# A third feed-forward that reads each expert's tokens by number, with plain weight transfers and its shared expert beside the final reads, and another ACT order in the last attention

## The chip, the core and the metric

The program runs on one core of one Trainium2 chip. The core has a matrix engine (PE, with its weight loads shown apart as PEld), a vector engine (DVE), a scalar engine (ACT), a general engine (POOL), and a sequencer that mainly issues transfers (SP). All sixteen DMA engines of the core serve the transfers that SP, ACT and POOL issue. The metric is the device time of one execution in microseconds (us); lower is better.

## The reference, cut to what matters

Four layers follow each other, each an attention over a context and a feed-forward; `x` holds 16 x 64 tokens of width 256. The change touches the third feed-forward, a mixture of 16 experts with a capacity, and the fourth attention.

```python
def _L2_ffn_ref(hidden_states, gate_w, w_gate, w_up, w_down, sw_gate, sw_up, sw_down):
    E, K, I = (16, 4, 176)
    CAP = 128
    scores = softmax(x @ gate_w.T)
    topk_w, topk_i = top_k(scores, K)
    topk_w = topk_w / (topk_w.sum(-1, keepdims=True) + 1e-20)
    ...                                   # rank of each (token, choice) inside its expert
    slot = where(rank < CAP, rank, CAP)   # later ones are dropped
    xg = xpad[buf]                        # 128 token rows for each expert
    gact = silu(einsum('ech,ehi->eci', xg, w_gate))
    mid = gact * einsum('ech,ehi->eci', xg, w_up)
    eout = einsum('eci,eih->ech', mid, w_down) * wbuf[..., None]
    y = zeros.at[buf.reshape(-1)].add(eout.reshape(-1, h))
    shared = silu(x @ sw_gate) * (x @ sw_up) @ sw_down
    return y + shared
```

The fourth attention (`_L3_xattn_ref`) projects normed, scaled and rounded tokens with weights that are scaled by input channel, over itself and over the context (8 key heads, 16 query heads in each), then rounds the output and projects it once more.

## The kernel before

The tokens lie as 8 tiles of 128 rows (`resid`, `norm`) and, after a layernorm, transposed as `xT` (two chunks of 128 channels by 1024 tokens). The program is a row of blocks. In a block each engine has its own list of instructions, and semaphores between them set the order; at the end of a block all engines meet, so no engine starts the next block before the last one, SP's issuing included, has finished this one.

The third feed-forward (`ffn2`) runs these blocks one after the other:

1. `clear_slots` (lines 1068 to 1083): SP writes 2 MB of zeros to `L2_slots` in memory, a table of 16 experts x 128 rows.
2. `FfnWeights` (lines 265 to 279): SP issues the first two chunks of the shared expert's weights (`wgu`, `wd`).
3. `meanwhile`: `fetch` of the last attention, two blocks that issue its constants and its first weights (`raw`, `kv`).
4. `layernorm`, which also clears the accumulator `acc` on POOL.
5. `router2` (line 566): PE computes logits, DVE the softmax, the four best of each token as ones in `oh`, and `mask`. PE then counts with a triangular matrix how many earlier tokens chose the same expert (`rank`). From that DVE makes `put` (the row of `L2_slots` to which a token goes, or a spare row), `get` (the row from which its result comes) and `weight`.
6. `ffn` with `beside=scatter` (lines 282 and 892): the shared expert on PE, ACT and DVE, in four chunks. Beside it POOL issues 32 indirect writes (8 tiles x 4 choices) of 128 rows each to `L2_slots`, waits for them, reads all 2 MB back as `xg`, issues four indirect weight reads, and waits for `xg`.
7. A block of 32 transposes turns `xg` into `xgT`.
8. The experts' loop: per expert eight products (`products_of`, line 989), silu on ACT, product on DVE, two output products (`output`, line 998), a copy to `xg`, a write of 128 KB to `L2_outs`. POOL fetches each next expert's weights (128 rows of 4864 bytes) with an indirect read, four buffers deep, when `output` has freed a buffer.
9. The final reads: POOL issues 32 indirect reads `back` from `L2_outs`, and DVE adds four weighted rows to `acc` for each tile (line 1063).
10. `add_gated` (line 398) adds `acc` to `resid`.

The fourth attention (`attn3`, line 1677) is one block of 36 steps written out by hand. Step `i` projects tile `i` in four parts (`project`, two banks in turn; the ring lets a part start when ACT has evacuated the part two places before), turns the normed parts of tile `i-1` (`turn`, three times), turns and multiplies the probabilities of tile `i-2`, and outputs tile `i-4`. DVE makes statistics, softmax and rounding; POOL normalises (`normalise`, line 2001) and makes the low parts of weights (`low_part`, line 1992). In 20 of the steps (`PREPARED`) ACT prepares a piece of weights for a later head group: it scales it by channel (`q`, `k`, `v` pieces, line 1944) and copies the high part (line 1948); in 7 steps (`TAKES`) DVE rounds half of the tokens for another projection, and ACT scales them into `xb` (line 1954). All this stands on ACT between the last evacuation of a step and the store of the turned keys `kT` (line 1906), for which the third `turn` waits.

## Time and profile before

| what | value |
|---|---|
| median of 3 runs | 1890.3 us (1888.55 to 1895.66) |
| the profiled execution | 1894.22 us, span 1892.5 us |
| PE busy, PEld busy | 1439.3 us (76%), 990.6 us (52%) |
| DVE, ACT, POOL busy | 1048.9 (55%), 717.4 (38%), 559.7 us (30%) |
| granted TensorE clock, mean | 0.843 |
| third feed-forward, first issue to the start of `add_gated` | 1018.2 to 1221.3 us |
| fourth attention, first statistics to the last output products | 1224 to 1680 us |

The span is the time from the first to the last instruction of the profiled execution; the device time is 1.7 us longer. Busy shares are averages over stages with different limits, so the prediction reads each stage by itself: what ran at which time, and which wait ended last there. The granted clock is given as a share of 2.4 GHz; 0.50 is 1.2 GHz.

### The profile page before, as it was taken

What the parts mean: (1) busy time and instruction counts of PE and PEld (TensorE: products, weight loads), DVE (VectorE), ACT (ScalarE), POOL (GpSimd) and SP (SyncE); (2) the same over time, 40 slices, a digit from 0 to 9 for tenths busy, and PEclk for the clock granted to TensorE, in tenths of its full rate; (3) what the DMA queues carried; (4) which work ended last, traced back from release to release, by engine and by line L of the source; (5) the groups of instructions that cost most, each with busy time, mean ns of one, the idle gap of its engine ahead of it and who ended that gap; (6) DMA issues with size and microseconds to landing.
All of it is one profiled execution on the core that took longest, in us unless ns stands there. A gap on an engine that the chain in (4) does not pass through costs nothing. (4 is left out here: it accounts for less than half of the span.)

```text
span 1892.5 us, 24449 instructions
## 1 busy us (share of the span) xinstructions
PE 1439.3 (76%) x7950; PEld 990.6 (52%) x7950; DVE 1048.9 (55%) x2542; ACT 717.4 (38%) x1387; POOL 559.7 (30%) x786
## 2 busy tenths in 40 slices
PE   4899983799997668557773767058899999958874
PEld 2666652455554544433331446036678778844773
DVE  3677646222223334778883422476999888844212
ACT  2454431111112211298883111046676767621100
POOL 1121110000000000111111433557889888812011
PEclk9899985899998789765555789567999999968997
DMA  4000000332330010089997236211110000014373
GB/s 190 1 0 0 0 0 22 100 96 79 97 83 15 1 59 25 0 148 186 180 179 167 68 138 205 79 34 34 56 34 24 23 24 2 1 59 180 116 251 118
DMA packets 184376, 145.48 MB, mean 77 GB/s; under 512 B 143356, under 2 KB 162652, under 8 KB 181980
## 3 DMA queue, kind: packets, MB, share of 16 engines
q1 hardware_dynamic: 172156, 92.16, 20.8%
q0 software_dynamic: 9328, 48.11, 7.3%
q10 hardware_dynamic: 2800, 4.06, 0.6%
q8 instruction: 48, 0.79, 0.2%
q14 instruction: 44, 0.36, 0.1%
HBM read 94.09 MB, written 14.55 MB: 57 GB/s over the span
## 5 line engine op out<-in xcount | busy, mean ns | idle before, releaser
L2001 POOL TENSOR_SCALAR qs<-qs,neg_mean,rstdh 128x128 f32<-128x128 f32 x384 | 218.2, 582 | 3.4
L237 POOL TENSOR_TENSOR rstd<-ve,mhalf 128x4 f32<-128x4 f32 x20 | 20.5, 1027 | 538.0 <-DVE ve L225 538.0
L824 PE MATMUL psum<-xT,wgu 128*128 128x512 f32 x384 | 175.0, 599 | 4.9 <-DMA wd<-in_L_dn 4.9
L2582 DVE TENSOR_REDUCE m<-psum 128x1 f32<-128x1024 f32 x128 | 151.7, 1221 | 30.7 <-PE psum L2506 28.8
L2552 ACT ACTIVATE pi<-psum,nb,sq 128x1024 uint16<-128x1024 f32 x128 | 153.2, 1201 | 23.4 <-POOL nb L2570 22.2
L177 PE MATMUL psum<-ident,norm 128*128 128x128 f32 x144 | 34.6, 427 | 159.4 <-ACT norm L252 139.3
L857 DVE TENSOR_TENSOR hT<-psum,silu 128x512 f32<-128x512 f32 x48 | 33.2, 692 | 186.6 <-ACT silu L847 186.6
L326 PE MATMUL psum<-xT,wgu 128*128 128x512 f32 (+1 forms) x224 | 104.3, 620 | 14.2 <-DVEq L358 14.2
L824 PEld LDWEIGHTS psum<-xT,wgu 128*128 128x128 f32 x384 | 73.8, 193 | 78.7 <-issue 70.9
L177 PEld LDWEIGHTS psum<-ident,norm 128*128 128x128 f32 x144 | 25.4, 214 | 169.0 <-ACT norm L252 147.6
L847 ACT ACTIVATE silu<-psum 128x512 f32<-128x512 f32 x48 | 28.7, 597 | 220.7 <-PE psum L824 220.7
L989 PE MATMUL psum<-xgT,w 128*128 (+3 forms) x736 | 89.6, 280 | 21.4 <-DMA w<-in_L_w,widx 17.8
L989 PEld LDWEIGHTS psum<-xgT,w 128*128 128x128 f32 (+1 forms) x736 | 85.0, 183 | 29.8 <-issue 29.3
L2506 PE MATMUL psum<-kT,qT 64*128 64x512 bf16 x256 | 76.4, 595 | 28.0 <-ACT pi L2552 25.0
L1997 POOL TENSOR_TENSOR rstdh<-veh,mhalf 128x12 f32<-128x12 f32 x32 | 73.6, 2300 | 72.1 <-DVE veh L2060 72.1
L1516 POOL TENSOR_TENSOR rstdh<-veh,mhalf 128x4 f32<-128x4 f32 x40 | 40.3, 1008 | 183.7 <-DVE veh L1425 183.7
L2570 POOL TENSOR_SCALAR nb<-m,less 128x1 f32<-128x1 f32 x128 | 34.2, 267 | 201.3 <-DVE m L2582 201.3
L835 PE MATMUL psum<-wd,hT 128*128 128x256 f32 x384 | 90.8, 379 | 0.4 <-DVE hT L862 0.4
L835 PEld LDWEIGHTS psum<-wd,hT 128*128 128x128 f32 x384 | 72.9, 190 | 30.7 <-issue 22.5
L2046 DVE BATCH_NORM_STATS2 st<-qs 128x6 f32<-128x128 f32 x384 | 80.2, 277 | 12.8 <-ACT qs L1897 12.8
L2516 PEld LDWEIGHTS psum<-v,pT 128*128 128x128 bf16 x1024 | 37.2, 105 | 88.7 <-DMA pT<-pi 71.6
L1814 PE MATMUL psum<-wq,xq 128*128 128x512 f32 x256 | 73.4, 432 | 11.7 <-DVE xq L2022 11.7
(341 smaller groups left out, 3178.5 us busy)
## 6 DMA issues: line engine op xcount, KB each, us to landing
wgu<-in_L_gu SPq DMA_DIRECT2D x30, 256.0 KB, 2.7
by_row<-L_comb SPq DMA_DIRECT2D x16, 384.0 KB, 4.4
by_row<-L_comb SPq DMA_DIRECT2D x16, 256.0 KB, 4.5
raw<-in_L_wproj SPq DMA_DIRECT2D x8, 512.0 KB, 3.7
L_outs<-xg SPq DMA_DIRECT2D x31, 128.0 KB, 1.7
wd<-in_L_dn SPq DMA_DIRECT2D x24, 128.0 KB, 2.5
L_wq<-in_L_wq SPq DMA_DIRECT2D x1, 2048.0 KB
L_wo<-in_L_wo ACTq DMA_DIRECT2D x1, 2048.0 KB
```

The source lines that it names most:

```text
L177: last = c.nc.tensor.transpose(c.psum[:, t // 2, k * 256 + t % 2 * P:k * 256 + t % 2 * P + P], src[:, t, k * P:(k + 1) * P], c.ident[:])
L326: last = nc.tensor.matmul(c.psum[0:f, 2 * half + u, :], wgu[:, b, k, u * f:(u + 1) * f], xT[:, k, half * HALF:(half + 1) * HALF], start=k ...
L824: last = nc.tensor.matmul(c.psum[:, 2 * half + side, :], wgu[:, u, k, side * P:(side + 1) * P], c.xT[:, k, half * HALF:(half + 1) * HALF], ...
L835: last = nc.tensor.matmul(c.psum[:, 4 + 2 * half + q // 2, q % 2 * HID:(q % 2 + 1) * HID], hT[:, half, q * P:(q + 1) * P], wd[:, u, :], st ...
L989: last = nc.tensor.matmul((ups if side else gates)(u)[:, n * P:(n + 1) * P], w[:, u, at:at + f], xgT[:, k, bass.ds(m * P, P)], start=k == ...
L1814: last = nc.tensor.matmul(ps[:, bank, :], xq[:, XQ[s], k, tile], w_[:, low, k, :], start=k == 0 and low == 0, stop=k == KC - 1 and low == 1)
L1997: chain.after(g.tensor_tensor(rstd[:, n % 2, :], ve[:, n % 2, :], mhalf[:], ALU.pow))
L2001: last = g.tensor_scalar(part, part, neg_mean[:, n % 2, col:col + 1], rstd[:, n % 2, col:col + 1], ALU.add, ALU.mult)
L2046: chain.add(g.bn_stats(st6[:, 4 * ((1, 2, 0)[j]) + h, :], qs[:, slot(n, (1, 2, 0)[j]), h * HD:(h + 1) * HD]))
L2506: last = nc.tensor.matmul(c.psum[:, 2 * ((i * H + h) % 3) + f, :], qT[rows, int(h % 2 != f), h // 2, i * P:(i + 1) * P], kT[rows, h, :], s ...
L2552: nc.scalar.activation(pi[:, h % RING2, :], c.psum[:, 2 * ((i * H + h) % 3):2 * ((i * H + h) % 3) + 2, :].rearrange("p b n -> p (b n)"), A ...
L2582: g.tensor_reduce(m[:, h:h + 1], c.psum[:, 2 * ((i * H + h) % 3):2 * ((i * H + h) % 3) + 2, :], XY, ALU.max).then_inc(max_ready, 1)
```

## The change

In the third feed-forward nothing is scattered any more. The normed rows are written to `L2_slots` as they are (1 MB, plain). The router computes for each expert the number of the token in each of its 128 places: `taken` marks, for each tile of tokens, at which place of which expert each token stands (DVE, eight comparisons of 128 x 2048), and 128 small matrix products with the tokens' numbers sum this to `token_of`. Then POOL issues one indirect read of 128 rows per expert. The experts' weights come by plain transfers from SP, eight buffers deep, two before the layernorm and six during the router. The turning of the rows moves into the experts' loop. The shared expert moves to the end, beside the final reads, where DVE adds two tiles of them after each chunk. `fetch` moves behind the experts. `clear_slots`, the scatter, the block of transposes and the indirect weight reads are gone; `put` and `widx` too.

In the last attention ACT's preparation is cut in two: the scaling stays before the store of `kT`, the high part of scaled pieces moves to the end of the step; `scale_x` moves to the end of the step before, with a second buffer `xb_odd`. On POOL the second of the first two low parts waits for the first rounding on DVE.

```diff
-def router2(c, weight, put, get, widx):
+def router2(c, weight, get, token_of, put_rows):
...
+            @block.sync
+            def _(sp):
+                put_rows(sp)
...
+                pe.wait_ge(numbers, 3)
+                for t in range(NT):
+                    pe.wait_ge(ones_ready, t + 1)
+                    for e in range(E):
+                        last = nc.tensor.matmul(c.psum[:, 2, 2 * e:2 * e + 2], taken[:, t, e, :], token[:, t, :],
+                                                start=t == 0 and e == 0, stop=t == NT - 1 and e == E - 1)
+                last.then_inc(token_ready, 1)
...
-                chain.after(v.tensor_copy(widx[:], tile_row[:]))
                 dve.wait_ge(rank_ready, 1)
                 rank = c.psum[:, 1, 0:NT * E].rearrange("p (t e) -> p t e", t=NT)
+                chain.after(v.tensor_scalar(ranked[:], rank, 254.0, 1.0, ALU.min, ALU.add))
+                chain.after(v.tensor_tensor(ranked[:], ranked[:], mask[:], ALU.mult))
+                dve.wait_ge(numbers, 3)
+                for t in range(NT):
+                    v.tensor_tensor(taken[:, t], place[:].unsqueeze(1).to_broadcast([P, E, P]),
+                                    bc(ranked[:, t, :], [P, E, P]), ALU.is_equal).then_inc(ones_ready, 1)
...
-                chain.after(v.tensor_tensor(slot_of[:], slot_of[:], spare[:], ALU.subtract))
-                chain.after(v.tensor_tensor(slot_of[:], slot_of[:], keep[:], ALU.mult))
-                chain.after(v.tensor_tensor(put[:], slot_of[:], spare[:], ALU.add))
+                dve.wait_ge(token_ready, 1)
+                chain.after(v.tensor_reduce(token_sum[:], c.psum[:, 2, 0:2 * E].rearrange("p (e n) -> p e n", n=2), X, ALU.add))
+                chain.after(v.tensor_copy(token_of[:], token_sum[:]))
...
+class Experts2:
+    COUNT, RING, F, CHUNKS = 16, 8, 88, 2
...
+    def load(self, c, sp, m):
+        b = m % self.RING
+        sp.dma_start(self.w[:, b, :], c.dram["L2_w"][m * P:(m + 1) * P, :]).then_inc(self.w_in[b], 16)
...
+def experts2(c, experts, rows_out, token_of, y_out):
...
+                pool.wait_ge(rows_out, 16)
+                for m in range(E):
+                    nc.gpsimd.indirect_dma_start(xg[:, m, :], None, d["L2_slots"][0:TOK, :],
+                                                 bass.IndirectOffsetOnAxis(ap=token_of[:, m:m + 1], axis=0)
+                                                 ).then_inc(x_in[m], 16)
...
+                for m in range(E + 2):
+                    if m < E:
+                        turn(m)
+                    if 0 <= m - 1 < E:
+                        products_of(m - 1)
+                    if 0 <= m - 2 < E:
+                        output(m - 2)
...
+                    sp.wait_ge(y_stored, m + 1)
+                    sp.dma_start(d["L2_outs"][m], xg[:, m, :]).then_inc(y_out, 16)
+                    if m + experts.RING < E:
+                        experts.load(c, sp, m + experts.RING)
...
 def ffn2(c, meanwhile=None):
-        slots_zeroed = clear_slots(c, st, "L2", tiles)
         early = FfnWeights(c, st, d["L2s_gu"], d["L2s_dn"], 88)
+        experts = Experts2(c, st)
...
+        layernorm(c, c.resid, c.norm, c.xT, clear=acc)
...
+        router2(c, weight, get, token_of, put_rows)
+        experts2(c, experts, rows_out, token_of, y_out)
         if meanwhile is not None:
             meanwhile()
...
+        def combine(dve, j):
+            for t in range(2 * j, 2 * j + 2):
+                dve.wait_ge(gathered[t], 16 * K)
...
+        shared_ffn(c, early, c.xT, acc, 0, 4, beside=gather, combine=combine)
         add_gated(c, acc, 6)
...
-                    if prepared_in(i) is not None:
-                        high_part(prepared_in(i))
-                    if i in TAKES and i > 0:
-                        scale_x(*TAKES[i])
+                    made = prepared_in(i)
+                    if made is not None:
+                        scale_raw(made)
+                        if pieces[made][1][0] == "p":
+                            high_part(made)
...
                     if live(i - 2):
                         scale_out(i - 2)
+                    if made is not None and pieces[made][1][0] != "p":
+                        high_part(made)
+                    if i + 1 in TAKES:
+                        scale_x(*TAKES[i + 1])
...
                 for n in first:
+                    if n:
+                        pool.wait_ge(x_ready, 1)
                     low_part(n)
```

`shared_ffn` is the shared expert's loop of `ffn` with its four chunks written out, and calls `combine` after a chunk's additions to `acc`.

On POOL, the third feed-forward after its router stood so (`L_slots` is `L2_slots`, `L_outs` is `L2_outs`, `w` a weight buffer):

```order
L922 DMA L_slots<-norm,put 6144x256 x32
L926 DMA xg<-L_slots 128x16x256
L914 DMA w<-in_L_w,widx 128x1216 x4
L299 UNCONDITIONAL_BRANCH
L973 UNCONDITIONAL_BRANCH
L914 DMA w<-in_L_w,widx 128x1216 x12
L972 UNCONDITIONAL_BRANCH
L1045 UNCONDITIONAL_BRANCH
L1049 DMA back<-L_outs,get 128x256 x32
```

and stands now, with a branch at each end of a block:

```order
L1226 UNCONDITIONAL_BRANCH
L1230 DMA xg<-L_slots,token_of 128x256 x16
L1225 UNCONDITIONAL_BRANCH
L1135 UNCONDITIONAL_BRANCH
L1353 DMA back<-L_outs,get 128x256 x32
L1133 UNCONDITIONAL_BRANCH
```

The 32 writes, the read of the whole table and the 16 weight reads have left POOL's queue, 16 row reads have come in, and the 32 final reads stand in the shared expert's block.

On DVE, the end of the router stood so, from the scaled choice weights `rw` on:

```order
L637 TENSOR_TENSOR rw<-top,small 128x32
L638 CAST widx<-tile_row 128x16
L641 TENSOR_TENSOR slot<-psum,first 128x128
...
L649 TENSOR_SCALAR get<-slot_of 128x32
L650 TENSOR_TENSOR slot_of<-slot_of,spare 128x32
L651 TENSOR_TENSOR slot_of<-slot_of,keep 128x32
L652 TENSOR_TENSOR put<-slot_of,spare 128x32
```

and stands now:

```order
L661 TENSOR_TENSOR rw<-top,small 128x32
L664 TENSOR_SCALAR ranked<-psum 128x128
L665 TENSOR_TENSOR ranked<-ranked,mask 128x128
L668 TENSOR_TENSOR taken<-place,ranked 128x2048 x8
L670 TENSOR_TENSOR slot<-psum,first 128x128
...
L678 TENSOR_SCALAR get<-slot_of 128x32
L680 TENSOR_REDUCE token_sum<-psum 128x16
L681 CAST token_of<-token_sum 128x16
```

Eight comparisons of 2048 elements have come in ahead of the places, and three small operations and a copy have gone.

On ACT, the end of step 2 of the last attention, which prepares a `q` piece and in which tokens are taken, stood so, from the evacuation of `v` to the first one of step 3:

```order
L1897 ACTIVATE v<-psum 128x512
L1944 ACTIVATE raw<-raw,w_scale 128x512 x2
L1948 ACTIVATE wq_395<-raw 128x2x512
L1954 ACTIVATE norm<-xT,in_inv 128x512 x2
L1906 ACTIVATE kT<-psum,L_norms 128x512
L1916 ACTIVATE probsT<-psum 128x512
L1906 ACTIVATE qT<-psum,L_norms 128x4x2x64 x2
L1924 ACTIVATE norm<-psum,smooth_inv 128x128 x8
L1897 ACTIVATE qs<-psum 128x512
```

and stands now:

```order
L2161 ACTIVATE v<-psum 128x512
L2204 ACTIVATE raw<-raw,w_scale 128x512 x2
L2170 ACTIVATE kT<-psum,L_norms 128x512
L2180 ACTIVATE probsT<-psum 128x512
L2170 ACTIVATE qT<-psum,L_norms 128x4x2x64 x2
L2188 ACTIVATE norm<-psum,smooth_inv 128x128 x8
L2216 ACTIVATE wq_419<-raw 128x2x512
L2222 ACTIVATE norm<-xT,in_inv 128x512 x2
L2161 ACTIVATE qs<-psum 128x512
```

The copy of the high part (`wq`) and the scaling of tokens (`norm<-xT`, here for step 3) have moved from before the store of `kT` to before the first evacuation of the next step.

## Rows read from the trace of the kernel before

**Rows 1.** Windows: microseconds; busy time (instructions) by engine; granted clock, DMA.

```profile
1128.00:1177.00 49.00, 43.66 (x320) 38.72 (x320) 13.52 (x32) 6.09 (x16) 11.26 (x12) 1.00 0.63 196
1177.00:1224.00 47.00, 0.00 (x0) 0.00 (x0) 17.88 (x34) 0.00 (x0) 30.34 (x32) 0.50 0.31 89
1300.00:1400.00 100.00, 86.07 (x547) 68.32 (x546) 88.48 (x210) 68.93 (x143) 81.62 (x97) 0.93 0.12 38
```

**Rows 2.** Timeline before the layernorm: start, length, engine, line; idle in brackets.

```profile
1018.21 0.42 SPq L1081 DMA_DIRECT2D L_slots<-zeros  x1
...
1025.01 0.34 SPq L1548 DMA_DIRECT2D L_ln<-in_L_ln  x1
...
1031.13 1.41 DVE L219 BATCH_NORM_STATS2 stats<-resid 128x6 f32<-128x256 f32 x4 [14.65 <-PEq L1669]
```

**Rows 3.** Weight issues on SP of line 278: least, median, most in ns.

```profile
L278 SPq DMA_DIRECT2D wgu<-in_L_gu x2: 328/420/512, 672.2 to 673.1; - x2
L278 SPq DMA_DIRECT2D wgu<-in_L2s_gu x2: 1187/1390/1592, 1019.0 to 1022.0; - x2
```

**Rows 4.** Timeline, first and last step from the places on in the router (DVE).

```profile
1055.18 0.29 DVE L641 TENSOR_TENSOR slot<-psum,first 128x128 f32<-128x128 f32 x1
...
1059.90 0.19 DVE L652 TENSOR_TENSOR put<-slot_of,spare 128x32 uint32<-128x32 f32 x1
```

**Rows 5.** Timeline, two DVE operations with two inputs.

```profile
1221.32 2.35 DVE L398 SCALAR_TENSOR_TENSOR resid<-acc,gate,resid 128x2048 f32<-128x2048 f32 x1 [0.53 <-PEq L1044]
...
1286.42 0.69 DVE L2021 TENSOR_TENSOR norm<-norm 128x1024 bf16<-128x1024 bf16 x1
```

**Rows 6.** Timeline of the third feed-forward after its router.

```profile
1060.99 8.81 PE L326 MATMUL psum<-xT,wgu 128*88 128x512 f32 x16 [6.04 <-DVEq L358]
...
1104.27 1.29 DVE L379 TENSOR_TENSOR acc<-psum,acc 128x512 f32<-128x512 f32 x2 [0.44 <-PE psum L336]
...
1134.09 1.03 PE L998 MATMUL psum<-w,hT 88*128 88x256 f32 x4
...
1136.71 1.03 PE L998 MATMUL psum<-w,hT 88*128 88x256 f32 x4
...
1173.72 0.42 DVE L1026 COPY xg<-psum 128x256 f32<-128x256 f32 x1 [0.66 <-PE psum L998]
...
1177.09 0.95 POOL L1049 DMA_INDIRECT back<-L_outs,get  x1 [11.75 <-PEq L1044]
...
1183.58 2.05 DVE L1063 SCALAR_TENSOR_TENSOR acc<-back,weight,acc 128x256 f32<-128x256 f32 x4 [9.44 <-DMA back<-L_outs,get]
...
1218.75 2.04 DVE L1063 SCALAR_TENSOR_TENSOR acc<-back,weight,acc 128x256 f32<-128x256 f32 x4 [2.94 <-DMA back<-L_outs,get]
```

**Rows 7.** DMA issues: queue, count, median microseconds from issue to landing.

```profile
back<-L_outs,get POOLq DMA_INDIRECT x32, 2.7
```

**Rows 8.** Waits of PE in the last attention: total microseconds, times, longest.

```profile
PE psum L1823 <- ACT kT L1906: 13.8, 11, 3.7
```

**Rows 9.** Lines of the last attention: busy microseconds, mean ns.

```profile
L2020 DVE TENSOR_SCALAR norm<-norm 128x1024 bf16<-128x1024 bf16 x39 | 17.3, 444 | 1.3
```

**Rows 10.** Timeline of the last attention: its start, and the third transpose of four steps.

```profile
1243.35 4.84 POOL L1992 TENSOR_TENSOR wq<-raw,wq 128x1024 fp32r<-128x1024 f32 x2 [3.05 <-ACT wq L1948]
...
1246.02 2.45 DVE L2020 TENSOR_SCALAR norm<-norm 128x1024 bf16<-128x1024 bf16 x1
...
1285.74 0.63 PE L1823 MATMUL psum<-ident,qs 128*128 128x128 f32 x4 [2.67 <-ACT kT L1906]
...
1304.52 1.09 PE L1823 MATMUL psum<-ident,qs 128*128 128x128 f32 x4 [3.67 <-ACT kT L1906]
...
1498.79 0.63 PE L1823 MATMUL psum<-ident,qs 128*128 128x128 f32 x4 [0.58 <-ACT kT L1906]
...
1511.66 0.63 PE L1823 MATMUL psum<-ident,qs 128*128 128x128 f32 x4 [0.58 <-ACT kT L1906]
```

**Rows 11.** Windows of two steps of the last attention.

```profile
1305.00:1310.00 5.00, 5.00 (x31) 4.45 (x29) 2.56 (x3) 3.48 (x10) 5.00 (x9) 0.50 0.00 0
```

More of the change, by code:

```diff
@@ L589, in router2 @@
         first = c.sb(st, "first", [P, E])
-        spare = c.sb(st, "spare", [P, NT, K])
-        tile_row = c.sb(st, "tile_row", [P, E])
+        counted = c.sb(st, "counted", [P, P + NT + 1])
+        place = c.sb(st, "place", [P, P], BF16)
+        token = c.sb(st, "token", [P, NT, 2], BF16)
+        ranked = c.sb(st, "ranked", [P, NT, E], BF16)
+        token_sum = c.sb(st, "token_sum", [P, E])
+        taken = c.sb(st, "taken", [P, NT, E, P], BF16)
         slot = c.sb(st, "slot", [P, NT, E])
@@ L1094, in ffn2, with _, put_rows @@
 def ffn2(c, meanwhile=None):
-    d, K, tiles = c.dram, 4, 16
+    nc, d, K = c.nc, c.dram, 4
     with ExitStack() as st:
-        slots_zeroed = clear_slots(c, st, "L2", tiles)
         early = FfnWeights(c, st, d["L2s_gu"], d["L2s_dn"], 88)
+        experts = Experts2(c, st)
+        rows_out, y_out, chain_s = (c.sem(st, n) for n in ("rows_out", "y_out", "chain"))
+        gathered = [c.sem(st, f"gathered{t}") for t in range(NT)]
+        acc, weight = c.sb(st, "acc", [P, NT, HID]), c.sb(st, "weight", [P, NT, K])
+        get, token_of = c.sb(st, "get", [P, NT, K], U32), c.sb(st, "token_of", [P, experts.COUNT], U32)
+        back = c.sb(st, "back", [P, NT, K, HID])
+        with nc.Block() as block:
+            @block.sync
+            def _(sp):
+                for m in range(2):
+                    experts.load(c, sp, m)
+        layernorm(c, c.resid, c.norm, c.xT, clear=acc)
+        def put_rows(sp):
+            sp.dma_start(d["L2_slots"][0:TOK].rearrange("(t p) d -> p t d", p=P), c.norm[:]).then_inc(rows_out, 16)
+            for m in range(2, experts.RING):
+                experts.load(c, sp, m)
+        router2(c, weight, get, token_of, put_rows)
+        experts2(c, experts, rows_out, token_of, y_out)
@@ new lines, in ffn2 @@
+        counts = [0]
+        def combine(dve, j):
+            chain = Chain(dve, chain_s, counts[0])
+            for t in range(2 * j, 2 * j + 2):
+                dve.wait_ge(gathered[t], 16 * K)
+                for k in range(K):
+                    chain.after(nc.vector.scalar_tensor_tensor(
+                        out=acc[:, t, :], in0=back[:, t, k, :], scalar=weight[:, t, k:k + 1], in1=acc[:, t, :],
+                        op0=ALU.mult, op1=ALU.add))
+                    counts[0] += 1
@@ L1958, in _ @@
                 for n in first:
+                    scale_raw(n)
                     high_part(n)
```

236 lines of the change are left out of this document (199 added, 37 removed).

## The prediction, made before the changed kernel ran

> **What bounds the kernel now.** First I read the page's shares (PE 76% of the span, clock 0.84): no engine is full, so each stage has to be read by itself. The windows [rows 1] split it. In the experts' loop PE is busy 43.66 of 49 us at clock 1.00 and DVE, ACT and POOL have much time left: PE and its short gaps set the pace, one expert in 2.62 us (two `output` rows in a row, 1134.09 and 1136.71 [rows 6]). In the final reads PE does nothing at all and POOL issues for 30.34 of 47 us: the indirect reads set the end. In the last attention (1300 to 1400) PE has 86.07 and DVE 88.48 of 100: two engines are nearly full, and which of them ends last changes from step to step.
>
> The timeline gives the lengths of the third feed-forward. From SP's first zeros to the layernorm 12.9 us pass (1018.21 to 1031.13 [rows 2]), in which DVE idles. From the router's last operation on [rows 4] the shared expert with the scatter, the read of `xg`, its transposes and the loop go from 1060.99 to 1177.09, 116.1 us; the final reads and their sums from there to 1220.79, 43.7 us [rows 6]. The shared expert's last addition ends at 1105.56; it runs beside the scatter, and after it come the transposes, and then the loop.
>
> In the waits of the last attention PE waits 11 times for `kT` on ACT, 13.8 us together [rows 8]. The two long ones, 2.67 and 3.67, are in steps 2 and 3 [rows 10].
>
> **The change part by part.** The profiled run took 1894.2 us, 3.9 above the median; the sum is made against it.
>
> *A, start to layernorm.* The zeros, their wait and the constants' and first weights' issues (`fetch`, 6.1 us from 1025.01 to 1031.13 [rows 2]) leave this place. What stays are four weight issues and two new ones for experts. The four last 1.2 to 1.6 us now, behind 2 MB of zeros; the same form earlier took 0.33 to 0.51 [rows 3]. Six at 0.5 are 3.0; with two block ends (0.8, a choice) the layernorm starts some 3.8 us after the beginning, for 12.9: **-9.1**. If an issue stays at 1.2 to 1.6 us, it is -4; below, -9.5.
>
> *B, router.* Added are eight `taken` of 2048 elements with two inputs. The nearest rows are 2.35 us for 2048 elements of 4 bytes and 0.69 for 1024 of 2 bytes, some 1.22 for 2048 [rows 5]. Operands are of 2 bytes here, but one of them is one element repeated 128 times, so I take the slow end less a little, 2.30: 18.4. Two `ranked` operations and the last sum and cast are some 1.0 (0.2 to 0.3 each as in [rows 4]); four small ones of 0.22 with their gaps go, -0.9. The 128 small products lie beside DVE's comparisons, since a tile's 16 are shorter than a comparison, and the tail lies beside the places, which last 4.2 us from 1055.18 to about 1059.4 [rows 4]; without that cover the last tile's 16 would cost some 2 us. SP's writing of the rows and six loads lie beside the whole router. **+18.5**, bounds +9.7 and +19.3.
>
> On the repeated element: the Trainium skill, "Vector Engine (DVE) Microarchitecture Reference", section 5.1, lets an operation with two sources take two elements per cycle only where all tensors are of 16 bits with a step of one, and reports one element read 16 times as a source at one per cycle on trn2. No row here shows that; by a reading that looks at the width alone, B would be +9.7, by this rule +18.5.
>
> *C, scatter to last expert.* Removed: the 32 indirect writes, the read of 2 MB, the block of transposes, and the loop as it stood, 116.1 us. In their place:
> - to the first landed row read: 0.6 for issue, 2.7 as the final reads have it [rows 7], then transposes and ACT's store, the first products at about 5.2;
> - 16 experts at 2.62 plus two transposes, which are 0.63/4 each [rows 10]: 2.62 + 0.3 = 2.92, so 46.7. The output waits one expert longer for `h`, so ACT's and DVE's steps lie beside the next products. The row reads, one each 1.3 us as the final ones (41.7 us for 32 [rows 6]), stay ahead of that; eight weight buffers are loaded before;
> - PE comes from the router at clock 0.50 ([rows 6]: 16 shared products then took 8.81 us at first): +2.2 for the first 4 to 5 us; 0.7 for block ends;
> - the last copy, its write and the block's end, 3.4 as 1173.72 to 1177.09 now [rows 6].
>
> That is 58.0, and `fetch` now stands behind it with its 6.1: 116.1 - 64.1 = **-52.0**. A reading in which row reads go at 4 us each, since they share DMA engines with writes and weights, would give -35.
>
> *D, shared expert with final reads.* Its last addition to `acc` comes 44.6 us after its first product (1060.99 to 1105.56 [rows 6]); PE, DVE and ACT have the same work in the same order, and after a gap PE begins at half clock as it did. The 32 reads would have landed 41.7 us after their start, in time for the last chunk. The last chunk's two tiles then stand behind its additions: 8 operations of 2.05/4 = 0.51, 4.1 us [rows 6]. The other six tiles' stand on DVE between chunks; what waits behind them are the next chunk's `hidden` products and PE's output products. DVE has the room, as 17.88 us of 47 were its whole part [rows 1]. 48.7 for 43.7: **+5.1**; if a combine between chunks holds PE up, at most 12 operations of 0.51 more, +6.
>
> *E, last attention.* At the start POOL's two low parts (4.84 us for both) ran beside DVE's first rounding, which took 2.45 us against a mean of 0.44 [rows 9, 10]; with the second low part held back, that is -2.0, and +0.5 for PE's second piece: -1.5. In the steps the high part and `scale_x` no longer stand ahead of `kT`. The waits of 2.67 and 3.67 [rows 10] go, and with them the fall of the clock: at 1305 it is 0.50 with PE busy throughout [rows 11], and third transposes are 18.8 us apart there (1285.74 to 1304.52) for 12.87 (1498.79 to 1511.66) at full clock [rows 10]. 5.9 us of that one step and as much in part of the next: -10 with the waits. Of four steps like the two last rows I take 0.5 each, -2. **-13.5**. Against it: in 1300 to 1400 DVE is at 88% [rows 1], so that it may end last where ACT did before: then only about -3. The moved pieces now delay the first evacuation of the next step by up to 1.6 us; PE's ring of two banks hides some of it. If the clock also held in later steps, -18.
>
> Sum: -9.1 + 18.5 - 52.0 + 5.1 - 13.5 = -51.0; 1894.2 - 51.0 - 3.9 = 1839.3, **1840 us**.
>
> **The rivals.**
> 1. `taken` runs at two elements per cycle (the width speaks for it, the repeated element against): B is 8.7 lower, **1831**. Chance 0.12.
> 2. The order in the last attention gives almost nothing, since DVE ends last (88% speaks for it; the two waits with 2.67 and 3.67 and the fall of the clock against): E is -3, **1850**. 0.17.
> 3. PE stays at 0.50 through the experts' loop, since it waits a little in each expert: 43.66/49 of 46.7 once more, +42, **1882**. The loop before ran at 1.00 with gaps of the same size [rows 1], which speaks against it. 0.03.
> 4. The change doesn't do what it says: row reads, not PE, pace the loop. The gain would be gone at 2.92 + 51/16 = 6.1 us an expert; at 5.5 us the time is **1881**. One in 1.3 us in the final reads speaks against it. 0.03.
> 5. The other side: the high part at the end of a step makes the first evacuation late, PE waits at each such step and its clock falls there. A step at half clock costs some 5.9 us more (above); 12 steps with pieces moved, 71, with E's gain gone: 1840 + 13.5 + 71 = **1924**, and slower than before from 7 such steps on. In steady stages the clock is 0.93 [rows 1] in spite of ACT's waits, and a wait moves from one place to another of the same step. 0.03.
>
> **How the numbers follow.** 0.62 for the forecast, whose own range is 1832 to 1848 (A's slow end +5, D's +6, C's small terms by 3). The range 1822 to 1862 takes in rivals 1 and 2 with bounds of their own: below, 1831 with E at -18 and A at its best, less the 2.2 of a cold start; above, 1850 with A's slow end and D's +6. That leaves out rivals 3 to 5 and little more. A measurement of this kernel can tell about 0.5%, 9.5 us, from no change. Faster: 0.62 + 0.12 + 0.17 = 0.91; same: rivals 3 and 4, 0.06; slower: 0.03.
>
> **What would show it.** A: the layernorm's first statistics some 4 us behind the first issue. B: eight `taken` rows of 2.3 us, no idle DVE before `token_sum`. C: `output` rows 2.9 us apart at clock 1.00, PE's waits on the row reads only at the first expert; last copy about 55 us after the block's start. D: the last combine 49 us after the first shared product, no wait on `back` in the last chunk. E: third transposes of steps 2 and 3 without wait on `kT`, clock above 0.9 there; first rounding of 0.44 us. Wrong it would be by `taken` near 1.2 us, by waits on `xg` reads in every expert, by a DVE-bound stretch where steps 2 and 3 stood, or by PE's first evacuations waiting for ACT in the steps with moved pieces.

## The result, and the profile after

The changed kernel takes 1842.8 us (median of 4, 1840.57 to 1845.34) for 1889.4 (median of 4), a ratio of 0.9748 with a 95% interval of 0.9721 to 0.9775. The forecast was 1840. The profiled execution has a span of 1841.9 us for 1892.5, 50.6 less. Of these 50.6, 4.0 lie ahead of the third feed-forward, in code that is the same in both: SP's first issue of this stage came at 1018.21 and now at 1014.17, and in the other runs of this study at 1012.8 to 1020.2. Without them 46.6 are left, as between the medians.

Timeline of the changed kernel (start, length, engine, line; idle in brackets), from the start of the third feed-forward to its last combination:

```profile
1014.17 0.36 SPq L278 DMA_DIRECT2D wgu<-in_L2s_gu  x1
...
1017.57 1.41 DVE L219 BATCH_NORM_STATS2 stats<-resid 128x6 f32<-128x256 f32 x4 [4.78 <-PEq L1333]
...
1042.08 17.70 DVE L668 TENSOR_TENSOR taken<-place,ranked 128x2048 bf16<-128x2048 bf16 x8
...
1064.19 0.17 DVE L681 CAST token_of<-token_sum 128x16 uint32<-128x16 f32 x1
...
1068.77 0.69 PE L1240 MATMUL psum<-ident,xg 128*128 128x128 f32 x2 [8.34 <-DMA xg<-L_slots,token_of]
...
1109.33 1.03 PE L1264 MATMUL psum<-experts,hT 88*128 88x256 f32 x4
...
1112.16 1.03 PE L1264 MATMUL psum<-experts,hT 88*128 88x256 f32 x4
...
1117.03 0.42 DVE L1305 COPY xg<-psum 128x256 f32<-128x256 f32 x1 [0.77 <-PE psum L1264]
1119.60 0.34 SPq L1811 DMA_DIRECT2D L_ln<-in_L_ln  x1
...
1125.63 9.69 PE L1154 MATMUL psum<-xT,wgu 128*88 128x512 f32 x16 [8.63 <-PEq L1932]
1126.22 0.94 POOL L1353 DMA_INDIRECT back<-L_outs,get  x1 [40.59 <-POOLq L1932]
...
1171.10 4.13 DVE L1364 SCALAR_TENSOR_TENSOR acc<-back,weight,acc 128x256 f32<-128x256 f32 x8
```

The first issue to the layernorm now lasts 3.40 us for 12.92 [rows 2]. The eight comparisons `taken` last 17.70, and the router's last operation ends at 1064.36. The first turn of an expert's rows is at 1068.77, outputs are 2.83 us apart (1109.33, 1112.16), the last copy is at 1117.03, `fetch` begins at 1119.60, and the final reads at 1126.22. The last combination ends at 1175.23, 49.0 us behind the first final read. One `taken` lasts 2.28 us (least, median, most in ns) and begins 2.20 behind the one before:

```profile
L668 DVE TENSOR_TENSOR taken<-place,ranked x8: 2280/2282/2292, 1042.1 to 1057.5; 128x2048 bf16<-128x2048 bf16 x8
```

| stage, in us of the profiled executions | before | after | moved | forecast |
|---|---|---|---|---|
| first issue to layernorm (A) | 12.92 | 3.40 | -9.5 | -9.1 |
| router, first product to last DVE operation (B) | 19.02 | 36.86 | +17.8 | +18.5 |
| router's end to the first final read (C) | 117.00 | 61.86 | -55.1 | -52.0 |
| first final read to `add_gated` (D) | 44.23 | 49.56 | +5.3 | +5.1 |
| `add_gated` to the first product of the last attention (E, start) | 29.28 | 27.76 | -1.5 | -1.5 |
| last attention, first to last products (E, steps) | 425.82 | 422.16 | -3.7 | -12.0 |

The last line is the one that is off. The waits of PE in the last attention (total microseconds, times, longest) that answer to [rows 8]:

```profile
PE psum L2078 <- ACT qs L2161: 9.0, 5, 3.7
PE psum L2073 <- ACT qs L2161: 8.8, 7, 2.8
...
PE psum L2087 <- ACT kT L2170: 2.2, 2, 1.4
```

The waits for `kT` fell from 13.8 to 2.2 us, as the change means them to. But the waits for the evacuation `qs`, which were 8.2 us before (6.9 and 1.3), are 17.8. Windows of steps 2 to 5, each from one step's first product of scores to the next step's (length; busy by engine; clock, DMA):

```profile
1223.96:1238.95 14.99, 13.40 (x65) 9.90 (x65) 11.12 (x28) 8.96 (x14) 14.09 (x16) 0.80 0.18 50
1238.95:1251.96 13.01, 10.85 (x64) 7.39 (x64) 10.58 (x28) 10.74 (x22) 9.83 (x15) 1.00 0.19 66
1251.96:1269.16 17.20, 14.26 (x80) 9.84 (x81) 16.64 (x36) 9.62 (x20) 13.91 (x16) 0.90 0.10 31
1269.16:1282.77 13.61, 12.50 (x80) 9.33 (x80) 10.44 (x30) 10.84 (x22) 10.42 (x15) 1.00 0.12 39
```

Steps 2 and 3 last 14.99 and 13.01 us where they lasted 18.13 and 19.24: this is the gain that was forecast. In step 3 the clock rose from 0.68 to 1.00; in step 2 it stayed low (0.78 before). Then step 4 lasts 17.20 for 15.69, with DVE busy for 16.64 of it and the clock at 0.90, and steps 6, 8 and 10 are long too (16.20, 17.12 and 14.07 for 13.04, 16.27 and 12.91). Timeline of the middle of step 4:

```profile
1256.59 1.36 DVE L2298 TENSOR_TENSOR xq<-norm 128x1024 fp32r<-128x1024 bf16 x1
...
1257.88 0.68 DVE L2342 TENSOR_REDUCE mx<-psum 128x8 f32<-128x512 f32 x1
1258.59 0.69 DVE L2343 TENSOR_TENSOR probs<-psum,mx 128x512 f32<-128x512 f32 x1
...
1259.31 0.63 ACT L2175 ACTIVATE probs<-probs 128x512 f32<-128x512 f32 x1 [3.71 <-DVE probs L2343]
1259.85 1.06 ACT L2161 ACTIVATE qs<-psum 128x512 f32<-128x512 f32 x2
...
1260.48 3.68 PE L2073 MATMUL psum<-kv,ctxT 128*128 128x512 f32 x4 [2.84 <-ACT qs L2161]
...
1260.81 2.34 POOL L2266 TENSOR_TENSOR wq<-raw,wq 128x1024 fp32r<-128x1024 f32 x1
1260.93 2.77 DVE L2351 TENSOR_TENSOR probs<-probs,mx 128x512 f32<-128x512 f32 x1
```

Read backwards from PE: it waits 2.84 us for `qs`; ACT evacuates it at 1259.85, behind the exponentials, which waited 3.71 us for `probs` of DVE; DVE came to `probs` only at 1258.59, since the rounding of newly taken tokens (to `xq`) stood ahead of it. In the kernel before, the same rounding lay in the long step 3 and ended as step 4 began (1307.54), and DVE then idled until the scores of step 4:

```profile
1303.84 0.43 DVE L2039 TENSOR_SCALAR norm<-norm 128x1024 bf16<-128x1024 bf16 x1 [0.34 <-ACT norm L1954]
...
1306.27 1.36 DVE L2022 TENSOR_TENSOR xq<-norm 128x1024 fp32r<-128x1024 bf16 x1
1311.26 0.69 DVE L2066 TENSOR_REDUCE mx<-psum 128x8 f32<-128x512 f32 x1 [3.63 <-PE psum L1832]
```

Now step 3 is 6.2 us shorter, and the rounding falls into step 4, ahead of the softmax. Next to that, one DVE operation (1260.93) lasts 2.77 us, and ends 0.55 behind the POOL low part that began just before it. Over the whole attention the same operation has a median of 0.735 us and a longest of 2.90:

```profile
L2351 DVE TENSOR_TENSOR probs<-probs,mx x32: 691/735/2902, 1233.0 to 1613.6; 128x512 f32<-128x512 f32 x32
```

Such meetings are not new: before the change the median was 0.734 us and the longest 2.89, and steps 6, 8 and 10 had one each (2.80 to 2.84 us). In step 4 there was none.

### The profile page after: what moved, and what is told of

The parts are those of the page before. It is cut to its first block and busy times, and to the rows that moved or that the text cites. A ratio compares the mean times of both kernels' runs of the same rounds, so it can differ in the third digit from the quotient of the medians.

```text
span 1841.9 us, 24566 instructions
## 1 busy us (share of the span) xinstructions
PE 1439.1 (78%) x8078; PEld 989.0 (54%) x8078; DVE 1063.7 (58%) x2546; ACT 716.5 (39%) x1398; POOL 526.0 (29%) x756
## 5 line engine op out<-in xcount | busy, mean ns | idle before, releaser
L853 PE MATMUL psum<-xT,wgu 128*128 128x512 f32 x384 | 175.0, 599 | 5.0 <-DMA wd<-in_L_dn 5.0
L326 PE MATMUL psum<-xT,wgu 128*128 128x512 f32 x160 | 74.7, 622 | 8.1 <-DVEq L358 8.1
L2129 PE MATMUL psum<-wp,attnT 128*128 128x256 f32 x512 | 76.6, 306 | 4.2 <-DVE attnT L2298 4.2
L2129 PEld LDWEIGHTS psum<-wp,attnT 128*128 128x128 f32 x512 | 69.6, 204 | 13.5 <-issue 11.6
```

Of the source, the lines that this page charges most:

```text
L326: last = nc.tensor.matmul(c.psum[0:f, 2 * half + u, :], wgu[:, b, k, u * f:(u + 1) * f], xT[:, k, half * HALF:(half + 1) * HALF], start=k ...
L853: last = nc.tensor.matmul(c.psum[:, 2 * half + side, :], wgu[:, u, k, side * P:(side + 1) * P], c.xT[:, k, half * HALF:(half + 1) * HALF], ...
L2129: last = nc.tensor.matmul(ps[:, bank, 0:HID], attnT[:, h, :], weights.wp[:, x % 2, low, h, :], start=h == 0 and low == 0, stop=h == 7 and ...
```

## The experiments

Theory: terms A to D went as forecast; in the last attention the wait for `kT` was real, but behind it DVE's work in the steps with a rounding of tokens ends last, so a good part of the gain is given back there. Rivals: the order on ACT is what ends last (its exponentials, or the tokens' scaling); the 5 us are chance; or the attention gave all that was forecast and a loss hides elsewhere. Each kernel's time below is the median of its 5 or 6 runs with their range; times of stages and steps are those of its profiled execution. The first four experiments ran on one chip; the changed kernel was run again, on the same chip as the three that follow it here; the last ones ran on two others. The kernel before had medians of 1887.5 to 1892.0 us on these chips.

**The last attention as before.** The function `attn3` of the kernel before, in the changed kernel.

> The changed kernel with the last attention as it was before. Theory of the trace (the new ACT order takes PE's waits for kT away, 13.8 us, and gives 9 us of them back as waits for the first evacuations): last attention 5 us longer than in the changed kernel, median about 1848 us. Theory of the prediction (the new order is worth 13.5 us, and an equal loss hides elsewhere): about 1856 us. If the change in the attention does nothing and the 5 us are chance: 1843 us.

Measured: 1850.3 us (1845.11 to 1851.53), 5.7 to 7.5 above the two medians of the changed kernel; start and steps of the attention 29.80 and 424.42 us. The waits are those of before:

```profile
PE psum L2086 <- ACT kT L2169: 14.8, 11, 3.7
...
PE psum L2077 <- ACT qs L2160: 6.6, 5, 3.5
...
PE psum L2072 <- ACT qs L2160: 0.9, 3, 0.4
```

So the attention's part is worth 5.7 to 7.5 us, not 13.5 and not nothing.

**The tokens' scaling back in its own step.**

```diff
+                    if i in TAKES and i > 0:
+                        scale_x(*TAKES[i])
                     if live(i - 1):
                         store(i - 1, 0)
...
-                    if i + 1 in TAKES:
-                        scale_x(*TAKES[i + 1])
```

> The changed kernel, only ACT's scaling of tokens (scale_x) is put back ahead of the store of kT in its own step; the high part of scaled weights stays at the end of the step. If the tokens' early scaling lets DVE start its rounding earlier, ahead of the softmax's maximum, and so delays ACT's exponentials and the evacuations behind them: waits for evacuations in steps 4 to 10 get shorter, waits for kT come back by 1.3 us a step in 4 steps, in all the same within 3 us. If the tokens' place only costs ACT time: 5 us slower than the changed kernel, 1848 us.

Measured: 1837.6 us (1836.20 to 1840.05), the attention's steps 416.79. Neither expectation held: it is 5 to 7 us faster. Windows of its steps 2 and 4:

```profile
1227.03:1245.21 18.18, 15.60 (x65) 11.55 (x65) 13.65 (x30) 9.14 (x14) 14.90 (x18) 0.69 0.20 59
1258.57:1271.85 13.28, 12.57 (x80) 9.25 (x80) 12.87 (x32) 9.63 (x20) 10.20 (x14) 1.00 0.13 41
```

Step 2 lost 3.2 us again, with the clock at 0.69, and step 4 gained 3.9. Step 3 lasts 13.37 us here too, so the moved tokens are not what the change's gain in step 3 needs; what is left of the change there is the moved high part.

**The exponentials behind the second evacuation.**

```diff
                         evacuate(i, 0)
+                        evacuate(i, 1)
                     if live(i - 2):
                         exps(i - 2)
                     if live(i):
-                        evacuate(i, 1)
                         evacuate(i, 2)
```

> The changed kernel, ACT's exponentials of a step placed behind the second evacuation instead of ahead of it. If ACT's order alone holds PE in steps 4, 6, 8 and 10 (the second evacuation stands behind exponentials that wait for DVE): PE's waits of 2.8, 1.9, 3.7 and 3.0 us for evacuations vanish and the last attention gets 6 to 10 us shorter, median about 1835 us. If DVE's work is the bound in these steps (16.4 of 17 us busy): the waits move to the third evacuation, the turned rows or the probabilities, and the time stays within 3 us of 1843.

Measured: 1840.7 us (1838.85 to 1842.13), 2 to 4 us from the changed kernel's two medians. The waits moved by one place, to the ring's next user (`output`, L2129), and to `probs` of DVE:

```profile
PE psum L2129 <- ACT qs L2161: 9.3, 5, 3.7
PE psum L2105 <- DVE probs L2351: 7.0, 6, 2.1
...
PE psum L2073 <- ACT qs L2161: 3.5, 3, 1.5
```

Step 8 waits 3.75 us as before, at another instruction. But steps 4 and 6 became shorter, 14.52 and 14.64 us for 17.20 and 16.20:

```profile
1258.68:1273.20 14.52, 12.60 (x80) 9.26 (x81) 14.10 (x31) 9.75 (x21) 11.33 (x15) 1.00 0.11 29
1286.77:1301.41 14.64, 12.59 (x80) 9.25 (x80) 14.19 (x32) 9.47 (x20) 11.45 (x15) 1.00 0.16 53
```

PE's wait there is in two parts of at most 1.25 us, the clock stays at 1.00, and DVE, busy for 14.1 to 14.2 us, sets the length that is left. The attention's steps take 414.98 us, 4 to 7 less than in the two profiles of the changed kernel (422.16 and, below, 419.26); this profile is the shortest of its five executions. So ACT's order was a part of what ended last in steps 4 and 6, and was not in step 8. The theory that DVE alone does it is not shown.

**Ranks written out by ACT.** ACT writes the ranks of tiles 3 to 7 to full width, DVE compares these in place.

```diff
+                act.wait_ge(ranked_ready, 1)
+                for t in range(3, NT):
+                    nc.scalar.activation(taken[:, t], bc(ranked[:, t, :], [P, E, P]), ACT.Copy).then_inc(widened, 1)
...
                 for t in range(NT):
+                    if t >= 3:
+                        dve.wait_ge(widened, t - 2)
                     v.tensor_tensor(taken[:, t], place[:].unsqueeze(1).to_broadcast([P, E, P]),
-                                    bc(ranked[:, t, :], [P, E, P]), ALU.is_equal).then_inc(ones_ready, 1)
+                                    bc(ranked[:, t, :], [P, E, P]) if t < 3 else taken[:, t], ALU.is_equal
+                                    ).then_inc(ones_ready, 1)
```

> The changed kernel, ACT writes the ranks of five of eight tiles out to full width, and DVE compares these five with two inputs of step one, in place. If the repeated element is what holds taken at 2.2 us: the five comparisons take about 1.2 us each, the stretch of eight 12.7 us in place of 17.7, median about 1838 us. If any comparison of two inputs runs at one element per cycle: still 2.2 us each, no change, 1843 us. If ACT's copies take over 2.5 us each, DVE waits for them: 3 tiles and 5 copies, about 14 us.

Measured: 1835.4 us (1832.37 to 1837.74), the router 31.54 us for 36.86. Timeline on DVE:

```profile
1041.59 6.70 DVE L674 TENSOR_TENSOR taken<-place,ranked 128x2048 bf16<-128x2048 bf16 x3
...
1048.21 5.76 DVE L674 TENSOR_TENSOR taken<-place,taken 128x2048 bf16<-128x2048 bf16 x5
```

Three comparisons with a repeated element last 6.70 us, five without 5.76, so 2.2 and 1.15 each: the repeated element sets the price, as term B took it. This run also showed the attention's steps at 417.91 in place of 422.16, with the same code there. Its step 4, and in it PE's wait for `qs`:

```profile
1246.43:1260.95 14.52, 12.56 (x80) 9.25 (x80) 14.07 (x33) 9.63 (x20) 11.33 (x15) 1.00 0.12 36
```

```profile
1253.97 1.98 PE L2080 MATMUL psum<-kv,ctxT 128*128 128x512 f32 x4 [1.86 <-ACT qs L2168]
```

It lasts 14.52 us at full clock; the changed kernel's 17.20. The difference is all in that place: PE waits 1.86 us for 2.84, and the four products behind the wait take 1.98 us for 3.68. The wait is shorter since DVE came 0.98 us sooner into step 4: in step 3 its operation on `probs` met POOL's low part later in its course and lasted 1.67 us, for 2.65 in the changed kernel:

```profile
1240.05 1.67 DVE L2358 TENSOR_TENSOR probs<-probs,mx 128x512 f32<-128x512 f32 x1
```

**The changed kernel again.**

> The changed kernel once more. If the length of steps 4 and 6 of the last attention (17.2 and 16.2 us in its profile, 14.5 and 14.6 in the run with widened ranks, whose attention is the same code) hangs on whether the clock falls at a wait of about 2 us: these steps may come out at 14.5 now, and the attention at 418 in place of 422 us. If the two programs differ for another reason: 422 us again. Median in either case 1840 to 1845 us.

Measured: 1844.5 us (1836.46 to 1846.44), the attention's steps 419.26. Steps 4 and 10:

```profile
1254.00:1271.26 17.26, 14.25 (x80) 9.83 (x81) 16.68 (x37) 9.64 (x20) 13.97 (x16) 0.90 0.11 31
1342.08:1357.72 15.64, 12.56 (x81) 10.81 (x81) 15.13 (x35) 9.64 (x20) 12.46 (x15) 0.89 0.11 35
```

Steps 4 and 6 came out long again (17.26 and 16.23), as they did in the next experiment (17.22 and 16.19), so they are no chance of single executions; step 10 and the last steps do vary (15.64 here, 14.07 in the first profile). In step 4 the run with widened ranks had a shorter wait of PE. Its step 6 had the same (1.89 us for 1.90 and 1.93) and kept the clock all the same; why is open. With the attention's code of the changed kernel, four profiles here have 417.91 to 423.19 us for its steps (the next experiment has the longest), so a difference within this range between single profiles shows nothing by itself.

**Fetch beside the shared expert.** The two blocks of `fetch` are gone; SP and ACT issue the same transfers at the start of the shared expert's block.

```diff
-        if meanwhile is not None:
-            meanwhile()
...
             def _(sp):
+                also[0](sp)
...
             def _(act):
+                also[1](act)
```

> The changed kernel, the issues of fetch moved from two blocks of their own into the block of the shared expert, ahead of what SP and ACT do there. Theory of the prediction (fetch behind the experts costs its 6.1 to 6.6 us, since nothing runs beside it): 6 us faster, about 1836 us; and since PE then idles 2 to 3 us instead of 8.6 between the last expert and the shared expert, its first 16 products may keep the high clock (7.0 in place of 9.7 us), about 1834 us. Rival: SP's ten issues and the weights they bring delay the shared expert's own weights or the final reads; then the end of the block comes as late as now, 1842 us.

Measured: 1835.9 us (1831.43 to 1845.01); router's end to first final read 56.16 for 61.86, and to `add_gated` 48.64 for 49.56, 6.6 together. PE's first products of the shared expert:

```profile
1119.46 8.77 PE L1155 MATMUL psum<-xT,wgu 128*88 128x512 f32 x16 [2.65 <-PEq L1227]
```

PE idled 2.65 us in place of 8.63, and these 16 still took 8.77 us for 9.69 and 7.03 at full clock (the second chunk's): the gap of 2.65 us did not spare most of the slow start. With the same code there and gaps of 2.63 to 2.65 us they took 9.88, 9.82 and 9.86 in three of the runs below, but 7.07 in the last:

```profile
1121.11 7.07 PE L1162 MATMUL psum<-xT,wgu 128*88 128x512 f32 x16 [2.65 <-PEq L1234]
```

So the second part of the expectation, the high clock, came true in one of five.

**Half takes.** The rounding of tokens and their scaling are cut by channel chunk into twelve.

```diff
+        HALVES = {1: (4, 5), 2: (6, 7), **{i: (i + 5,) for i in range(3, 11)}}
...
-                        take(*TAKES[i])
-                        taken_by_now[0] += 1
+                    for h in HALVES.get(i, ()):
+                        wait(dve, a_ready, quantised)
+                        take_half(h)
+                        taken_by_now[0] += 1
```

> The changed kernel, the rounding of tokens on DVE and their scaling on ACT cut by channel chunk into twelve halves, two in each of steps 1 and 2, one in each of steps 3 to 10, instead of six whole ones in steps 1, 2, 3, 5, 7 and 9. If DVE's work in a step with a whole one (14.1 us and more, against 12.4 of PE) sets steps 4 to 10: steps 4, 6, 8 and 10 fall from 14 to 17 us to 12.4 to 13, the last attention gets 6 to 10 us shorter, median about 1835 us. If it is the order on ACT (its exponentials between two evacuations) or anything else that waits: within 3 us of 1843.

Measured: 1843.0 us (1841.03 to 1845.75), a miss. Windows of steps 5 and 6:

```profile
1270.17:1284.86 14.69, 12.77 (x80) 9.25 (x81) 14.17 (x35) 10.24 (x21) 11.51 (x15) 1.00 0.12 36
1284.86:1299.55 14.69, 12.78 (x81) 9.26 (x81) 14.18 (x35) 9.96 (x20) 11.51 (x15) 1.00 0.13 37
```

The steps are even now, 14.69 us each, and DVE is busy for 14.17 of it while PE could do with 12.77: DVE does set them. What failed is, first, the price of a half. Its five operations took 0.43, 0.43, 0.43, 0.55 and 0.82 us, 2.66 together, where a whole one takes 0.57, 0.56, 0.56, 0.82 and 1.36, 3.87: cutting adds 1.45 us of DVE work for each pair. Second, in each of steps 4 to 8 the operation on `probs` met a low part of POOL and took 2.78 to 2.82 us for 0.69, some 2.1 of DVE's 14.17. The attention's steps took 418.86 us, within the range of the uncut code.

**All three.** Widened ranks, fetch beside, half takes.

> The changed kernel with the ranks of five tiles widened by ACT, fetch beside the shared expert, and half takes. If the three gains stand at different places and add up: 1842.8 - 5.3 - 6 to 9 - 6 to 10, 1818 to 1826 us. If one takes the cover of another: above 1830 us.

Measured: 1836.8 us (1827.24 to 1842.67); router 31.53, router's end to `add_gated` 106.7 for 111.4, attention's steps 419.40. So the expectation of 1818 to 1826 failed. The first two gains stand in their stages (5.3 and 4.7 us) and the half takes give none; the median, in a range of 15 us, does not show that the two add up. The first issue of this profile was 4.7 us later than in the changed kernel's.

**Low parts in four.** A low part as four operations of 256 columns.

```diff
-                    g.tensor_tensor(weights.target(n, 1), weights.staged(n), weights.target(n, 0).bitcast(F32),
-                                    ALU.subtract).then_inc(lo_done, 1)
+                    for k, part in at:
+                        last = g.tensor_tensor(low[:, k, part], raw[:, k, part], high[:, k, part], ALU.subtract)
+                    last.then_inc(lo_done, 1)
```

> The changed kernel, each low part on POOL issued as four operations of 256 columns instead of one of 1024 (2.35 us). In the runs so far a DVE operation that begins beside a low part ends about 0.55 us behind POOL's end (2.77 us in place of 0.7), 6 to 9 times in steps 2 to 11 of the last attention. If DVE gets in between POOL's pieces: these operations take at most 1.3 us, DVE's work in steps 4, 6, 8 and 10 falls by 1.5 us each, the attention gets 5 to 9 us shorter, median about 1836 us. If POOL's next piece always comes first: still 2.8 us, and 1843 us. If four short operations cost POOL more than one: POOL's rows get late, PE waits for qs on POOL, slower.

Measured: 1842.9 us (1841.39 to 1844.63), no change; the attention's steps 421.17. Timeline in step 4, POOL's four and the DVE operation beside them:

```profile
1261.39 2.76 POOL L2270 TENSOR_TENSOR wq<-raw,wq 128x256 fp32r<-128x256 f32 x4
1261.51 3.19 DVE L2355 TENSOR_TENSOR probs<-probs,mx 128x512 f32<-128x512 f32 x1
```

DVE waited out all four: 3.19 us, worse than 2.77 beside the one of 2.34.

**Ranks, fetch and low parts in four, and the same with the tokens back.**

> The changed kernel with ranks of five tiles widened by ACT, fetch beside the shared expert, and the low part in four. If the gains add up: 1843.5 - 5.3 - 6.6, about 1832, and less what the low parts give, 1824 to 1828 us. If the low part gives nothing, 1832 us; without addition, above 1835 us.

> As the kernel before in this call, and ACT's scaling of tokens back ahead of kT in its own step. If the 5 us by which the changed kernel with that edit alone was faster come from the edit itself: 5 us faster than the kernel ahead of it here. If they came from where DVE's operations happened to meet POOL's low parts, which are cut in four here: the same within 3 us, or slower by the clock's fall in step 2 (18.2 in place of 15.0 us).

Measured: 1830.6 us (1829.76 to 1836.31) and 1831.4 (1826.79 to 1838.29). The first lies 12.3 us below the kernel with low parts in four alone, on the same chip: the gains of ranks and fetch add up. The 5 us of the tokens' old place did not come again; what they were is open, beyond that DVE's operations met POOL's low parts at other places there.

**Low parts on DVE.** With ranks and fetch; DVE makes the low parts (but the first two) behind `spread`, the end of its statistics of a step, and POOL none of these.

```diff
                         spread(i)
+                    if i and prepared_in(i - 1) is not None:
+                        low_part(prepared_in(i - 1))
...
                     normalise(i)
-                    if prepared_in(i) is not None:
-                        low_part(prepared_in(i))
```

> The changed kernel with the ranks of five tiles widened by ACT and fetch beside the shared expert; and the low parts of the last attention, but for the first two, are made by DVE behind its statistics of a step, not by POOL. If a DVE operation beside a POOL low part waits it out: no probs operation of 2.8 us is left, each is 0.7 us, DVE pays about 1.2 us for the low part instead of 2.1 for the wait, steps 4, 6, 8 and 10 get 1 us or more shorter and keep the clock, the last attention takes 412 to 417 us (422 and 419 in the changed kernel), median about 1825 us. If these waits cost nothing because something else ends last in the steps: attention 419 to 424 us, median about 1831 us, as with the low part on POOL. If DVE's added work is the more: over 424 us.

Measured: 1823.4 us (1820.02 to 1826.13), a ratio to the kernel before of 0.9629 (0.9600 to 0.9658), the fastest here; the attention's steps 413.33. The operation on `probs` never waits now (least, median, most in ns), and steps 4 and 6 are:

```profile
L2360 DVE TENSOR_TENSOR probs<-probs,mx x32: 691/692/848, 1226.9 to 1600.5; 128x512 f32<-128x512 f32 x32
```

```profile
1246.06:1260.76 14.70, 12.57 (x80) 9.25 (x80) 14.22 (x35) 9.63 (x20) 11.17 (x15) 1.00 0.15 37
1274.38:1290.56 16.18, 14.15 (x81) 10.54 (x81) 14.91 (x36) 9.35 (x19) 12.33 (x15) 0.89 0.12 39
```

Step 4 keeps the clock at 14.70 us; step 6 still lasts 16.18 at 0.89 with DVE busy for 14.91. Step 8 lasts 15.27 (17.12 in the changed kernel), step 10 15.60 (14.07 and 15.64), both at 0.89. So of the expectation the time and the waits on `probs` came true, and the shorter steps with the clock kept only in part. Steps 4 to 10 together take 99.2 us, for 102.0 and 103.7 in the two profiles of the changed kernel: the meetings of DVE and POOL were a part of what ended last there, some 3 to 4.5 us. The rest of the gain in the attention (6 to 9 us in all) lies in its later steps, in which the two profiles of the changed kernel differ by 4.6 us themselves. Before the change steps 4 to 10 took 97.3 us. What remains was not taken apart: the exponentials behind the second evacuation (97.7 us for these steps) were not tried together with this edit.

## Why the prediction was right, and where not

*A* held: issues that no longer stand behind the zeros took 0.36 to 0.41 us each, the layernorm began 3.40 us in, for 3.8.

*B* held: 2.20 us a comparison for 2.30. The sentence of the Trainium skill ("Vector Engine (DVE) Microarchitecture Reference", section 5.1) that it was weighed against agrees with both halves of what the runs show: 2.2 us with one element repeated, 1.15 with all steps of one. PE's small products lay beside DVE.

*C* was 3.1 short: an expert took 2.83 us for 2.92, 1.4 over the 16; the way from the last copy to the next issue 2.57 for 3.4; 0.9 is no gain, since the 116.1 us begin at the first shared product and the table's 117.0 at the router's end; the rest is the start. `fetch` took 6.6 for 6.1, and the experiment that hides it gives these back. No expert waited for its rows but the first and, for 0.47 us, the second.

*D* held: 49.0 us for 48.7 from first read to last combination.

*E* failed as a term: -13.5 were forecast, -5.2 measured in the first profile, 5.7 to 7.5 by the medians. Its start gave the 1.5: the second rounding operation fell from 2.45 [rows 10] to 0.43 us, though the one ahead of it still takes 2.60 beside the first low part, and DVE idled 0.5 us longer ahead of the stage (3.47 for 2.95). The step that failed is the one that let the freed steps run at PE's pace. Steps 2 and 3 gave 9.4 us for 10, and steps 17 to 20 gave 0.47 each (12.87 to 12.40). But steps 4 to 8 gave 5 back (71.8 before, 76.8 after), and the first steps and the last some 2.5. In steps 4, 6 and 8 DVE, with the rounding of taken tokens at the head of the step, came late to `probs`; ACT's exponentials waited for it, the evacuation stood behind these, and PE waited 2.84, 1.90 and 3.69 us for the evacuation, with a mean clock of 0.90, 0.89 and 0.80 in these steps. In steps 6 and 8 the rounding stood there before too, but in step 6 it now ends 5.0 us into the step, for 3.5. That chain is read from the trace, and the experiments bear it out in parts: with the exponentials moved, or with DVE sooner by 0.98 us, step 4 lasts 14.52 us. A DVE operation that waits out POOL's low part is one thing that makes DVE late, but these meetings were there before. Whether PE's clock falls at such a wait is not explained.

This is rival 2 in mechanism, to which 0.17 was given; the sentence on DVE at 88% had it. The windows of the kernel before said it more plainly: in steps 6, 7, 8 and 10 DVE was busy for 97% (12.63 of 13.04 us in step 6). Rival 5's place, the first evacuation, was right too, but the high part ahead of it cost only some 1 us there (steps 3 and 5), and what PE waited for in the long steps was the second.

By the profiles the sum is 4.4 us off: 51.0 forecast, 46.6 measured (without the 4.0 ahead of the stage), with A, B and C 4.2 better and D and E 8.5 worse. That errors of both signs met, so that the median came out 2.8 us from the forecast, is in part luck. Small slips in the sums move nothing: C's terms add to 58.2 and not 58.0, D's to +5.0, and B's bounds by the rows named are +9.9 and +18.9.

That a DVE operation waits for POOL is told in the Trainium skill, "SBUF — State Buffer", section "Who interferes with whom": a DVE operation with two inputs in SBUF and a GpSimd operation that reads SBUF exclude each other, and the second blocks until the first is done. The runs agree (2.77 us beside 2.34, ended 0.55 behind it; 0.69, at most 0.85, with no low part on POOL). The start of the attention had shown a like wait before the change, of an operation with one tensor as input ([rows 10], 2.45 for 0.44), and the prediction priced it only there.

## What to carry to other kernels

When a wait is taken from an engine, add up what each other engine does in that very step, contention with its neighbours included; the busy share of a window that mixes heavy and light steps (88%) hides that single steps are full (97%). A comparison of many elements with one repeated per row is worth widening on an idle engine when DVE is on the path. And a transfer's issue that needs nothing from a stage belongs beside the next stage's work, not between two blocks.

## What was not expected of the hardware

- A DVE operation on two inputs that begins 0.12 us behind a row of four POOL operations waits for all of them (3.19 us), though there are three ends between them.
- After an idle time of PE of 2.63 to 2.65 us the first 16 products of the shared expert took 8.77, 9.88, 9.82 and 9.86 us in four profiles, and 7.07 in a fifth; after one of 8.6 us, 8.55 to 9.78 in eight. At full clock they take 7.03. So a gap of 2.65 us mostly cost as much of the clock as one of 8.6, but not always.
- A wait of PE of 1.90 us in step 6 of the changed kernel went with a mean clock of 0.89, and one of 1.89 in the same step with widened ranks with 1.00; in step 10 waits of 2.98 us went with 1.00 in one execution of the changed kernel and 0.89 in the other. What decides it is open.
- Beside POOL's row of normalising operations, a DVE operation on 512 columns of the rounding cost 0.43 us and one on 1024 columns 0.57; without that row beside it, 1024 columns cost 0.43 as well.
